# Another order of work where attention hands over to the experts

### What does this kernel compute?

```python
# x: (16, 256, 256), context: (16, 120, 256)
h = layernorm(x)                                    # attention over the context
score = h @ W_a @ context^T                         # masked to a window around p_t
align = softmax(score) * gauss(position - p_t)
x = x + tanh(concat(align @ context, h) @ W_c^T)
h = layernorm(x)                                    # 8 experts, 2 of them per token
prob, expert = softmax(top_2(h @ gate_w^T))
y = sum over the 2 experts of prob * ((silu(h @ w1_e^T) * (h @ w2_e^T)) @ w3_e^T)
out = x + y
```

### What does the change do?

It is a change of order; no instruction is added or dropped. On GpSimd the first of the last scatters stands ahead of the last power, and the second and third additions stand between the last scatters. On ScalarE the first pair's high weights are made earlier in the step of batch 14, the rounding of its rows moves into the step of batch 15, and the second pair's weights and rows come before the first rounding of the hidden layer. On VectorE the second pair's normalisation and the first pair's low weights move from the step of batch 15 to that of batch 14, and what follows the last step is listed in another order. On TensorE the last numbering stands behind the third pair's output and the turn of the fifth pair's rows.

```diff
--- before.py
+++ after.py
@@ -594,15 +594,19 @@
                 if s >= 4:
                     scatter_tile(s - 4, 1)
 
+            scatter_tile(NB - 4, 0)
             power(NB)
-            for b in (NB - 4, NB - 3):
-                for j in range(QT):
-                    scatter_tile(b, j)
+            scatter_tile(NB - 4, 1)
+            scatter_tile(NB - 3, 0)
+            scatter_tile(NB - 3, 1)
             add(0)
-            for b in (NB - 2, NB - 1):
-                for j in range(QT):
-                    scatter_tile(b, j)
-            for k in range(1, SLOTS):
+            add(1)
+            scatter_tile(NB - 2, 0)
+            scatter_tile(NB - 2, 1)
+            add(2)
+            scatter_tile(NB - 1, 0)
+            scatter_tile(NB - 1, 1)
+            for k in range(3, SLOTS):
                 add(k)
 
 
@@ -626,6 +630,8 @@
                         t = act.activation(th[:, j, :], psO[:, j, 0:D], ACT.Tanh,
                                            scale=rstd[:, (o - 1) % RR, j:j + 1])
                     t.then_inc(s_th, 1)
+                if s == NB - 1:
+                    round_x(0)
                 if here(a):
                     act.wait_ge(s_t, after(a))
                     act.wait_ge(s_en, room(a, 1))
@@ -653,6 +659,8 @@
                     stage_high(0, 1)
                 if s in SPLIT_AT:
                     high(SPLIT_AT[s])
+                if s == NB - 2:
+                    stage_high(0, 0)
                 if here(a):
                     act.wait_ge(s_eTp, after(a))
                     act.wait_ge(s_o, room(a, 1))
@@ -660,9 +668,6 @@
                 if here(n):
                     act.wait_ge(s_v, after(n))
                     act.activation(vg[:, n % 2, :], psV[0:L, :], ACT.Copy, scale=gauss[:, n:n + 1]).then_inc(s_vg, 1)
-                if s == NB - 2:
-                    stage_high(0, 0)
-                    round_x(0)
                 if s == NB - 1:
                     silu(0, 0)
                 if group_ending(s - 2) is not None:
@@ -750,9 +755,9 @@
                 step(s)
 
             residual(NB - 1)
-            round_hidden(0, 0)
             stage_high(1, 0)
             round_x(1)
+            round_hidden(0, 0)
             new_rows(NB - 1)
             silu(0, 1)
             stage_high(1, 1)
@@ -1109,7 +1114,6 @@
                     keep_meta(0)
                 if a == NB - 1:
                     rest_of_x(0)
-                    stage_low(0, 0)
                 if here(n):
                     dve.wait_ge(s_x[n % XR], landed_x(n))
                     dve.bn_stats(bst[:, 0, :], xt[:, n % XR, 0, 0:D])
@@ -1158,8 +1162,6 @@
                     new_statistics(o)
                 if route:
                     without_best(r)
-                if a == NB - 1:
-                    normalise(1)
                 if table[2]:
                     early_rows()
                 if here(o):
@@ -1178,6 +1180,10 @@
                     second_ranks(r)
                 if s in SPLIT_AT:
                     low(SPLIT_AT[s])
+                if s == NB - 2:
+                    normalise(1)
+                    keep_meta(1)
+                    stage_low(0, 0)
                 if a == NB - 1:
                     stage_low(0, 1)
                 if table[0]:
@@ -1314,20 +1320,19 @@
 
             add_residual(NB - 1)
             gated(0, 0)
-            new_statistics(NB - 1)
+            stage_low(1, 0)
+            rest_of_x(1)
             row_slots(g - 1)
             rest_of_hidden(0, 0)
             row_numbers(g - 1)
+            new_statistics(NB - 1)
+            new_deviation(NB - 2)
             new_moments(NB - 1)
-            stage_low(1, 0)
-            new_deviation(NB - 2)
+            gated(0, 1)
             new_variance(NB - 1)
-            rest_of_x(1)
-            normalise(2)
-            keep_meta(1)
-            gated(0, 1)
             stage_low(1, 1)
             rest_of_hidden(0, 1)
+            normalise(2)
             take_scores(g)
             best_score(g)
 
@@ -1655,10 +1660,10 @@
                 hidden(j, 0)
                 if j == 1:
                     router(NB - 1)
+                output(j - 1)
+                turn_x(j + 1)
                 if j == 3:
                     number(NG - 1)
-                output(j - 1)
-                turn_x(j + 1)
                 hidden(j, 1)
             for j in range(PAIRS, SLOTS + 1):
                 if exists(j + 1):
```

### What did one profiled run look like?

How to read it: one execution, slowest core, us unless ns; L and a number is a source line. 1 busy time by engine, 2 the same in 40 slices (tenths; PEclk the granted TensorE clock), 3 DMA queues, 4 the chain that set the end, 5 groups by cost and what they waited for, 6 DMA issues and landing times.

```text
span 487.3 us, 10915 instructions
## 1 busy us (share of the span) xinstructions
PE 460.2 (94%) x3472; PEld 432.4 (89%) x3472; DVE 329.1 (68%) x903; ACT 266.6 (55%) x512; POOL 202.5 (42%) x179
## 2 busy tenths in 40 slices
PE   5999999999989875999999999999999999999993
PEld 5898999998889875999999999999999999986652
DVE  5798778778787654767767767767767767743221
ACT  2556555555655433656656656666566566543321
POOL 3114667676656174342242252342342342343322
PEclk9999999999999895999999999999999999999998
DMA  7777798855234193534234234243242343243222
GB/s 244 246 252 204 239 336 273 321 185 192 92 115 103 32 292 41 91 50 86 47 54 80 48 60 76 46 70 66 46 76 50 57 81 44 35 63 49 35 24 31
DMA packets 39687, 55.21 MB, mean 113 GB/s; under 512 B 4432, under 2 KB 35280, under 8 KB 38608
## 3 DMA queue, kind: packets, MB, share of 16 engines
q1 hardware_dynamic: 25776, 35.49, 23.5%
q0 software_dynamic: 13296, 18.23, 21.6%
q10 hardware_dynamic: 560, 0.79, 0.4%
HBM read 29.44 MB, written 25.05 MB: 112 GB/s over the span
## 4 chain that ended last, share of the span: by engine, by line
PE 84%; DVE 7%; issue 3%; POOL 2%; ACT 2%; DMA 1%; POOLq 0%; ACTq 0%; DVEq 0%
PE psY L1604 18%; PE psHa L1581 18%; PE psHb L1581 17%; PE psO L1483 4%; PE psHa L1618 3%; PE psX L1564 3%; PE psKV L1456 3%; PE psO L1507 3%; PE psSE L1445 3%; PE psHb L1618 2%; PE psKV L1489 2%; PE psR L1525 2%; PE psY L1641 2%; POOL expert_rows L557 1%; PE psXT L1465 1%
## 5 line engine op out<-in xcount | busy, mean ns | idle before, releaser
L584 POOL DMA_INDIRECT out_rows<-yb,meta x71 | 112.6, 1586 | 196.1 <-ACT yb L729 160.9
L1581 PE MATMUL psHa<-xt,stage 128*128 128x256 f32 x768 | 100.0, 288 | 10.0 <-DVE xt L1045 9.6
L1581 PEld LDWEIGHTS psHa<-xt,stage 128*128 128x128 f32 x768 | 96.7, 196 | 10.6 <-DVE xt L1045 10.0
L1604 PE MATMUL psY<-w,ht 128*128 x768 | 99.8, 287 | 0.4 <-issue 0.4
L1581 PE MATMUL psHb<-xt,stage 128*128 128x256 f32 x768 | 99.7, 286 | 0.2 <-ACT th L680 0.2
L1055 DVE TENSOR_TENSOR stage<-w,stage 128x1024 fp32r<-128x1024 f32 x64 | 78.5, 1226 | 28.9 <-ACT stage L699 27.6
L1604 PEld LDWEIGHTS psY<-w,ht 128*128 128x128 f32 x768 | 96.4, 196 | 0.9 <-issue 0.9
L1581 PEld LDWEIGHTS psHb<-xt,stage 128*128 128x128 f32 x768 | 93.9, 191 | 0.3 <-issue 0.3
L557 POOL DMA_INDIRECT expert_rows<-x,idx x64 | 66.5, 1039 | 41.9 <-DVE idx L942 26.1
L699 ACT ACTIVATE stage<-w 128x1024 fp32r x64 | 67.8, 1060 | 5.5 <-issue 1.6
L1061 DVE TENSOR_TENSOR sil<-sil,psHb 128x512 f32<-128x512 f32 x32 | 22.0, 687 | 47.0 <-ACT sil L716 47.0
(11 more groups left out here) (190 smaller groups left out, 608.4 us busy)
## 6 DMA issues: line engine op xcount, KB each, us to landing
xb<-expert_rows SPq DMA_DIRECT2D x32, 272.0 KB, 3.6
w<-w_experts SPq DMA_DIRECT2D x8, 1024.0 KB, 7.0
w<-w_experts SPq DMA_DIRECT2D x8, 512.0 KB, 4.5
out_rows<-x SPq DMA_DIRECT2D x16, 256.0 KB, 2.5
x<-x_in SPq DMA_DIRECT2D x15, 256.0 KB, 3.5
expert_rows<-tail SPq DMA_DIRECT2D x9, 272.0 KB
cx<-context SPq DMA_DIRECT2D x16, 120.0 KB, 3.5
out_rows<-yb,meta POOLq DMA_INDIRECT x71, 4.2
```

The lines of the kernel that those rows point to most:

```text
L584: pool.indirect_dma_start(out_d, bass.IndirectOffsetOnAxis(ap=meta[:, k % MR, h, NE:NE + 1].bitcast(I32), axis=0), yb[:, k % 2, h, :], Non ...
L1581: mm = pe.matmul(psH[h][:, m, side, :], stage[h][:, wpart, 2 * c + side, m * P:(m + 1) * P], xt2[:, j % 2, xpart, c, :], start=n == 0, sto ...
L1604: mm = pe.matmul(psY[:, h, :], ht[:, hpart, c, h * P:(h + 1) * P], w3_flat[:, ds(w + (wpart * W3 + c * D), D)], start=c == 0 and h == 0 an ...
```

### How fast was the old version?

| what | value |
|---|---|
| time, median of 3 | 489.26 us (488.85 to 489.43) |
| the profiled execution: its time / its span | 489.05 us / 487.3 us |
| TensorE matmul busy | 460.2 us, 94% |
| VectorE busy | 329.1 us, 68% |
| ScalarE busy | 266.6 us, 55% |
| GpSimd busy | 202.5 us, 42% |
| mean granted clock of TensorE | 0.983 of full speed |

### Faster or slower?

Change in run time: -3.2%.

The changed kernel takes 473.63 us (median; 473.53 to 473.95) against 489.12 us for the kernel before, measured beside it. The ratio is 0.9683, with a 95% interval of 0.9669 to 0.9697: 15.5 us less. The profiled execution's span fell from 487.3 to 471.8 us, and the forecast was 473.6 us.

The account below looks back on a forecast made before the run. TensorE, busy for 94% of the span, was taken to set the end. The terms 10.6 + 3.3 + 1.8 = 15.7 us, taken from 489.3 us, gave 473.6 us, range 470.5 to 479 us.

Parts of the forecast that it names:

- term for the additions: Second addition ahead of the last scatters on GpSimd: returns TensorE's 7.99 us wait and slower next 24 products, about 10.6 us.
- term for the numbering: Last tokens' numbering behind the third pair's second product on TensorE: that product's inputs are there in time, 3.3 us.
- term for the first pairs: Second pair's rows made first, ending a 1.60 us wait, plus a little from the first pair's earlier weights: 1.8 us.
- The step that missed: From about 200 us on the chain of waits is TensorE alone; the change pays only TensorE's waits where attention hands over.
- The strongest way to a slower end: Last scatters delay the ninth pair's rows, moved VectorE work delays the last attention step 2 us: 491 us; slower 0.03.

### Why the forecast met the time, and which step of it missed

**The main cause of the 15.5 us is where the second addition stands in GpSimd's order.** Before, GpSimd issued it only behind the eight last scatters, which had waited 12.96 us for their row numbers; ScalarE, which needs the landed addition to scale the fourth pair's result, waited 9.00 us, and TensorE, which needs the rows that ScalarE rounds next, stood 7.99 us. Moving the additions alone, with all else as before, took 488.90 us to 479.14 us, 9.8 us less; putting them back alone into the changed kernel gave 484.24 us and a stall of 9.19 us. Earlier row numbers are neither needed nor enough: with the additions moved and the row numbers as late as before, the stall was gone, and with the additions back and the row numbers 4.3 us earlier than before (163.75 against 168.05 us), it stayed.

**The forecast's term for the additions, 10.6 us, held.** The forecast expected the second addition to land before ScalarE asks, once it stands ahead of the last scatters; it does, and ScalarE's wait is 0.40 us. The term was made of the 8.0 us stall and of 2.6 us by which the next 24 products ran slower. The traces give 8.13 us gained between the starts of the fourth pair's second half and the sixth pair's first half, and 2.75 us for the slower products (11.81 us for a pair instead of 9.06 us), 10.9 us.

**The slow products belong to the price of a stall.** In the kernel before the granted clock was 0.58 of full speed in the 12 us from 182 to 194 us, and 1.00 in the same stretch of the changed kernel; the 24 products behind the stall took 5.49 us, where 24 at the full clock take 2.87 us. The Trainium skill says in "TensorE: Matmul & The Clock Gate", under "What's actually happening", that the throttled state is the default and activity releases it, with 1.2 GHz as the lower of the two speeds and 2.4 GHz as the full one. The trace agrees: the products behind the idle 7.99 us took 1.9 times as long, close to half speed, and then came back to pace with no further wait.

**The term for the numbering, 3.3 us, was right in size, but the loss behind it is not always paid in full.** The forecast expected that the third pair's output, once ahead of the last numbering, would start at once; it does. The traces give 3.41 us. Putting the numbering back alone cost 3.2 us by the ratios, but its executions lie in two groups, about 1.9 and 3.9 us above the changed kernel's median. The profiled one, of the shorter group, lost only 1.9 us at that place: TensorE waited as long, but the products behind the wait ran at full pace (3.13 us against 4.62 us in the kernel before).

**The term for the first pairs, 1.8 us, was too small.** The forecast took the 1.60 us that the second pair's first products waited and a little for the first pair. The wait is gone, the traces give 2.66 us, and putting the old order back alone cost 2.6 us. The first pair's products themselves start 0.82 us earlier, mostly because VectorE now makes the low weights for them while it waits for the last batch's scores. That they fit there, as the forecast said, held: the wait fell from 2.05 to 0.21 us.

**The step that missed is the one that let TensorE run on undisturbed once the stalls were gone.** The forecast read "from about 200 us on the chain of waits is TensorE alone", counted the stretch ahead of that, from 188 to 200 us, only by its slow products, and added up what was returned, with no term for another engine there. But between VectorE's operations for the sixth and the seventh pair stands the arithmetic that fills the table of later slots. In the kernel before, TensorE took 11.81 us for that stretch because of the slower products behind the stall, and VectorE, with 11.71 us from the one pair's rows to the next, just kept up. At the full clock it does not, as it takes 10.89 us: TensorE waited 1.04 us ahead of the seventh pair's first products, and the way from the sixth to the seventh pair took 10.73 us instead of 9.06 us, 1.67 us given back. When the rows were moved ahead of the table's last operations, that wait was gone, the way took 9.57 us and the kernel 472.18 us, ratio 0.9659 against 0.9683. So VectorE's order accounts for 1.2 us of the 1.67 us; the other 0.5 us stays open. What was returned is thus 2.7 + 3.4 + 10.9 = 17.0 us, and what was kept of it 17.0 - 1.7 = 15.3 us. That the forecast of 15.7 us came so close is in part luck: its terms were too small by 1.3 us together, 0.9 us of it in the first pairs, and this stood against a loss of 1.7 us that it did not have.

**The strongest way to a slower end, late rows for the ninth pair and a later last attention step, did not come about.** The last scatter, now behind two additions, was issued at 177.04 us, no later than before (178.75 us), and behind the seventh pair's first products TensorE waited only 1.2 us in all, in the single tiles at the end, against 1.1 us in the kernel before. VectorE takes up the last batch's scores at 124.72 us, against 124.55 us, a difference that the two traces already have at 101 us, ahead of the moved work.

### What carries over to other kernels?

When an engine issues its DMAs in order, ask of each wait in its list what stands behind it: here a result that another engine needed soon stood behind scatters whose rows were first loaded 21 us after the last of them (at 199.96 against 178.75 us in the kernel before), and it fitted into the time in which the engine waited for those scatters' inputs. When a stall is removed, go over the stretch behind it with the other engines' work at full pace: what just kept up before may now set the time, and that is to be taken off the gain. Price a stall of TensorE with the slower products behind it, and read from the trace whether they are slow, since after the wait of 1.9 us here they were in two traces and were not in a third.

### What did the runs show of the hardware?

A wait of 1.9 us ahead of the third pair's output was followed by slow products in two kernels (24 in 4.62 us in the kernel before, 4.54 us with the additions alone moved, at a granted clock of 0.64 from 164.2 to 169 us) and by full pace in a third (3.13 us with the numbering alone put back, at 1.00 from 161 to 165 us). In the third, other executions of the same kernel were 2 us longer (477.36 and 477.61 us against 475.48 and 475.66 us), with a mean granted clock over the whole span of 0.993 against 0.996 and 0.997. With the additions alone moved it was the same the other way round: the profiled execution, with the slow products, is one of two long ones (480.50 and 480.30 us, at 0.994 and 0.993), and two were 2.5 us shorter (477.98 and 477.75 us, both at 0.997). So the same wait at the same place may or may not cost the clock; the profiles do not settle what decides it.

The two halves of the late second addition occupy GpSimd for 1.6 us each, but ScalarE, which waits for the landing, goes on only 4.0 us after the start of the second (177.88 to 181.88 us with the additions put back). The Trainium skill's "DMA: Bandwidth & Descriptors", under "Anatomy of one DMA", puts most of a DMA's fixed cost of about 2 us into the receipt of the write. The trace agrees in so far as the time behind the issue (2.4 of the 4.0 us) is the longer part; what that time consists of cannot be seen in it.
